# Pixel loads on ScalarE's queue and one chunk's scaling ahead of a group's square root, in two chained normalise-and-convolve layers

### What is the reference?

```python
# x: (32, 96, 128, 128) f32
def _gn(v, G=32, eps=1e-5):            # groups of 3 channels, per image
    m = jnp.mean(g, axis=(2, 3, 4), keepdims=True)
    s = jnp.var(g, axis=(2, 3, 4), keepdims=True)
    return ((g - m) / jnp.sqrt(s + eps)).reshape(v.shape)

# layer 0: 3x3 depthwise convolution; its weights come from the pooled input, per image
x = x + _L0_conv_ref(_gn(x), w1, gamma, beta, running_mean, running_var, w2, b2, bias)
# layer 1: 9x9 depthwise convolution, one kernel per channel
x = x + _L1_conv_ref(_gn(x), diff_metric)
```

### What was edited?

The four pixel loads of a step are issued by ACT in place of SyncE, each at a place of its own in ACT's order. ACT scales and rounds chunk 0 of channel `o` before the square root and the first two normalisations. PE's variance matmul stands one bank later. The low parts stay where they were: chunks 0 and 2 on POOL, chunk 1 on DVE.

```diff
     @block.sync
-        def load(v, k): ...
         def step(turn, j):
-            if w.real:
-                load(w, 3)
-            if o.real:
-                if o.c == 0:
-                    load_tables(o)
-                load(o, 0)
+            if o.real and o.c == 0:
+                load_tables(o)
             if a.real:
                 halo_copies(a, 1)
-            if o.real:
-                load(o, 1)
-            if a.real:
                 halo_copies(a, 2)
             if n.real:
                 load_taps(n)
             if b.real:
                 store(b)
-            if o.real:
-                load(o, 2)
             if n.real:
                 halo_copies(n, 0)
     @block.scalar
+        def load(v, k):
+            src = d["x_rows"][bass.ds(v.u, 1), :, XB * k:XB * (k + 1), :].rearrange("a h b w -> h (a b) w")
+            if k < SPLIT:
+                need(act, x_low[(k + 1) % SPLIT], v.u + (k == SPLIT - 1))
+                act.dma_start(raw[v.stage(k)][:], src).then_inc(raw_loaded[v.stage(k)], 16)
+            else:
+                need(act, conv0_quad, QUADS * v.u)
+                act.dma_start(x_full[:], src).then_inc(full_loaded, 16)
         def step(turn, j):
+            if o.real:
+                load(o, 0)
             if a.real:
                 pair(a, 4, a)
+            if w.real:
+                load(w, 3)
+            if a.real:
                 for k in (6, 7):
                     high(a, k)
+            if o.real:
+                scale_x(o, 0)
+                high_x(o, 0)
+                load(o, 1)
             if n.real:
                 if j % GC == GC - 1:
                     root(n)
                 normalise(n, 0)
                 normalise(n, 1)
             if o.real:
-                scale_x(o, 0)
-                high_x(o, 0)
                 scale_x(o, 1)
             if n.real:
                 pair(n, 0, n)
             if o.real:
                 high_x(o, 1)
+                load(o, 2)
             if w.real:
                 scale_x(w, 3)
     @block.tensor
                     conv1(a, i)
                 if i == 0 and scaling:
                     mean(n)
+                if i == 1 and scaling:
+                    var(n)
                 if w.real:
                     conv0(w, i)
-                if i == 0 and scaling:
-                    var(n)
                 if i == 0 and a.real:
                     turn(a, 6)
                     turn(a, 7)
```

More of the change, by code:

```diff
@@ L528, in _ @@
     def _(sp):
[L530 to L537, removed]
         def load_tables(v):
```

### What does the profiler show before the change?

One profiled execution on the slowest core, in us unless ns is written; L12 is line 12 of the kernel. 1 busy time (PEld: TensorE's weight loads), 2 busy tenths in 40 slices (PEclk: granted clock), 3 DMA queues, 4 the chain that ended last, 5 costly groups with the idle time before them and its releaser, 6 DMA issues.

```text
span 4644.4 us, 131280 instructions
## 1 busy us (share of the span) xinstructions
PE 3593.8 (77%) x49888; PEld 3410.4 (73%) x49888; DVE 3712.9 (80%) x5173; ACT 2470.0 (53%) x4940; POOL 2987.4 (64%) x1111
## 2 busy tenths in 40 slices
PE   0000369898988888888889988888888888998886
PEld 0000268888888888888888888888888888898875
DVE  8999578888788877787788878787778778787873
ACT  0000246666665666666666666566556566656642
POOL 1000397877777777777777777777777777777740
PEclk9999989999999999999999999999999999999998
DMA  9999326666666667666676667666666667766666
GB/s 402 428 428 428 105 65 142 159 163 162 156 157 154 161 157 162 155 158 155 160 163 162 157 157 164 146 156 157 155 148 159 151 159 168 165 155 156 159 137 154
DMA packets 648697, 834.41 MB, mean 180 GB/s; under 512 B 94016, under 2 KB 586272, under 8 KB 623424
## 3 DMA queue, kind: packets, MB, share of 16 engines
q1 hardware_dynamic: 647776, 824.39, 67.9%
q10 hardware_dynamic: 224, 0.70, 0.0%
HBM read 433.69 MB, written 202.46 MB: 137 GB/s over the span
## 4 chain that ended last, share of the span: by engine, by line
PE 32%; issue 21%; SPq 10%; POOL 9%; DVE 9%; DMA 5%; ACT 2%; DVEq 0%; POOLq 0%; ACTq 0%
PE p L912 16%; PE p L955 11%; POOL band L715 8%; SPq L565 7%; PE pt L922 3%; DMA halo_top<-tile_lo 3%; DVE bnp L776 3%; DMA raw<-in_x_dram 2%; DVE x1row L758 2%; DVE tile_lo L828 2%; SPq L557 1%; PE pw L889 1%; ACT tile_hi L653 1%; DVE strip L835 1%; ACT raw L625 1%
## 5 line engine op out<-in xcount | busy, mean ns | idle before, releaser
L715 POOL TENSOR_TENSOR band<-mask,wrow 128x1548 f32<-128x1548 f32 x768 | 2457.6, 3206 | 647.0 <-PE p L912 645.5
L912 PE MATMUL p<-x_hi,band 128*128 128x127 f16 (+1 forms) x13824 | 1346.6, 227 | 262.6 <-POOL band L715 225.7
L912 PEld LDWEIGHTS p<-x_hi,band 128*128 128x128 f16 x13824 | 1139.3, 102 | 270.0 <-POOL band L715 193.6
L912 PE MATMUL p<-x_lo,band 128*128 128x127 f16 (+1 forms) x6912 | 1275.5, 228 | 0.0
L955 PE MATMUL p<-taps_hi,tile_hi 128*128 128x192 f16 (+2 forms) x4224 | 1032.6, 249 | 140.4 <-DMA halo_top<-tile_lo 128.3
L625 ACT ACTIVATE raw<-raw,table 128x128 f32<-128x128 f32 x2304 | 916.9, 481 | 310.5 <-DMA raw<-in_x_dram 309.9
L828 DVE TENSOR_TENSOR tile_lo<-pt,tile_hi 128x512 f16<-128x512 f32 x768 | 514.0, 687 | 686.4 <-ACT tile_hi L653 685.0
L955 PE MATMUL p<-taps_lo,tile_hi 128*128 128x192 f16 (+2 forms) x4224 | 1029.4, 248 | 0.0
L955 PE MATMUL p<-taps_hi,tile_lo 128*128 128x192 f16 (+2 forms) x4224 | 992.6, 248 | 0.0
L653 ACT ACTIVATE tile_hi<-pt 128x512 f16<-128x512 f32 x768 | 448.9, 591 | 1005.0 <-PE pt L922 1004.6
L767 DVE STREAM_TRANSPOSE strip<-x1row 128x1024 f32<-128x1024 f32 x384 | 889.0, 2315 | 0.0
(11 more groups left out here) (138 smaller groups left out, 4275.5 us busy)
## 6 DMA issues: line engine op xcount, KB each, us to landing
piece<-in_x_dram SPq DMA_DIRECT2D x96, 2048.0 KB, 21.9
out_dram<-strip SPq DMA_DIRECT2D x384, 512.0 KB, 6.2
raw<-in_x_dram SPq DMA_DIRECT2D x288, 512.0 KB, 5.6
x_full<-in_x_dram SPq DMA_DIRECT2D x96, 512.0 KB, 4.4
halo_bottom<-tile_hi SPq DMA_DIRECT2D x192, 160.0 KB, 3.1
halo_top<-tile_hi SPq DMA_DIRECT2D x192, 160.0 KB, 3.3
halo_bottom<-tile_hi SPq DMA_DIRECT2D x384, 80.0 KB, 3.1
halo_top<-tile_hi SPq DMA_DIRECT2D x384, 80.0 KB, 2.6
```

The source lines that it names most:

```text
L715: nc.gpsimd.tensor_tensor(band_words(q).rearrange("p (n a j) -> p n a j", n=n, j=K0), t["mask0"][:].rearrange("p (a j) -> p a j", j=K0).un ...
L912: ins = nc.tensor.matmul(p0[q % 2][:, b, first:last], band, x[:, image, first + dx - 1:last + dx - 1], start=n == 0, stop=n == len(work) - 1)
```

### How fast was the old version?

| what | value |
| --- | --- |
| median of 3 runs (lowest, highest) | 4640.09 us (4637.02, 4645.68) |
| the profiled execution: its time, its span | 4646.96 us, 4644.4 us |
| mean granted clock of PE | 0.948 |
| busy, share of the span | PE 77%, DVE 80%, POOL 64%, ACT 53% |
| chain that ended last | PE 32%, issue 21%, SPq 10%, POOL 9%, DVE 9%, DMA 5%, ACT 2% |
| pixel chunk load (raw), issue, landing | 288 of 512 KB, 0.43 us median, 5.6 us median |
| last chunk's load (x_full), landing | 96 of 512 KB, 4.4 us median |
| stretch 2068 to 2105 us | PE 34.67 us busy of 37, clock 1.00 |
| stretch 2028 to 2068 us | PE 31.05 us busy of 40, clock 0.87 |

### What was expected?

Two channels of a group were taken to run at PE's pace, the third to stall; 4 to 7.5 us back in each of 32 groups gave 130 to 240 us, less about 20, so 4,450 us, 8 times in 10 between 4,385 and 4,560.

### Did it help?

The kernel now needs 2.6% less time.

The changed kernel takes 4527.66 us (median of 4 runs, 4513.6 to 4535.67) against 4642.89 us in the same comparison. The ratio is 0.9744, with a 95% interval of 0.9709 to 0.9778: faster by 2.6%, or 115 us. The profiled execution spans 4511.2 us; PE's mean granted clock is 0.97 against 0.948, DVE is busy 86% of the span against 80%, POOL 67% against 64%.

What follows compares the result with a forecast made beforehand.

Steps and rivals of the forecast that it cites:

- The stall's chain: Third channel of each group: late high part delays low part, fifth band and fifth bank's matmuls; PE waits about 7 us a group.
- The step that failed: After the group's root: scales still ready at 2044.7, ScalarE's first tile of the next channel near 2049.5, 4 us sooner.
- The variance's matmul a bank later: PE's variance matmul, once a group: standing a bank later returns below 1 us a group.
- The loads' move: Pixel loads from SyncE to ScalarE: brings little, costs ScalarE four issues of 0.4 us a channel; about 20 us taken off in all.
- the late landing of the second chunk: Plain channels: second load follows the first chunk's rounding and lands 5.6 us later, where ScalarE already idled 3.1 us.
- cost that was feared: On ScalarE: four load issues of 0.4 us a channel, and the second load landing 5.6 us later in plain channels.
- The route to slower: ScalarE's queue and later loads delay tiles by 2.5 us in each of 64 plain channels, giving 4,670 us; slower 0.07.
- The scaling's term: Scaling and rounding ahead of the root in each group's third channel: 4 to 7.5 us back, times 32, 130 to 240 us.

### Why was the prediction nearly right, and where it missed?

The forecast was 4,450 us, a gain of 190 us, with 4,385 to 4,560 as its range. The kernel came to 4,528 us, a gain of 115: the direction and the range held, the size was too large.

The main cause of the measured outcome has two sides. The chunk's scaling ahead of the square root removes the stall in which PE (TensorE) waited for GpSimd's fifth band, the weights of its fifth group of images: 225.9 us over the run before, 25.9 after. And it makes GpSimd busy exactly while VectorE makes the group's scales, which holds VectorE's 128x1 multiplications until GpSimd's instruction ends: the medians of three of them rose from 0.16 us to 0.69, 3.12 and 2.83. With these multiplications rewritten to read one tensor each, and nothing else changed, the kernel took 4,344 us in place of 4,528; with their form kept and GpSimd held back until the scales were ready, 4,331 us. The same rewriting in the kernel before gave nothing, 4,643 us.

The Trainium skill, SBUF — State Buffer, section Who interferes with whom, states this rule: a VectorE instruction with two SBUF inputs contends with a GpSimd instruction that reads SBUF. By that rule the traces agree: 0.16 us beside an idle GpSimd, 3.12 us where a GpSimd instruction was running when the second of these multiplications began (30 of 32 groups), and 0.21 us there with one tensor input.

The steps of the forecast, in order:

- The stall's chain was read correctly: high part, low part, fifth band, fifth bank. With the scaling moved alone, GpSimd's wait for the high part fell from 337.9 to 88.2 us and PE's for bands from 225.9 to 24.9.
- The step that failed: the time at which the scales are ready, 4.5 us after the root, was taken as unchanged, so that ScalarE's first tile of the next channel would come 4 us sooner. It came 1.9 us later: 15.3 us after the root in the median group, against 13.4. ScalarE's wait for the scales rose from 143.4 to 326.6 us over the run, and PE's wait for the normalisation behind it to 138.4 us. The forecast counted 130 to 240 us for this move. Alone it measured 16 us (4,627 us), and with the hold taken away 219 us (4,440 against 4,659 in that comparison). Without the hold the first tile came 9.4 us after the root, the 4 us of the forecast. So this term was sound for a kernel whose small operations stay at 0.16 us.
- The variance's matmul a bank later was put at under 1 us a group. It measured 64 us, 2 us a group (4,627 against 4,563). In the kernel with the scaling alone, 6 of 32 groups had the variance's multiplication held by a band as well, with steps of 51.2 to 54.1 us against 46.4; the kernel before had 5 such groups, which the forecast did not see. Above the median those six steps come to 39 us; after the matmul's move five held steps come to 13 us above theirs, which is 26 of the 64. The rest is about 1.1 us a group in the median step, 46.4 to 45.3.
- The loads' move was booked as a small cost, with the late landing of the second chunk taken off. It gained: 35 us (4,563 against 4,528), with intervals of the two ratios that lie just apart. The means of a group's three steps went from 45.7, 38.5 and 37.6 us to 45.3, 38.2 and 36.8, 1.6 us a group. Neither cost that was feared is seen: an issue of 0.39 us lay within a rounding of 1.06 us that ScalarE was doing at the time, and ScalarE's wait for chunk loads went from 319.7 to 251.8 us. Two things went with it: GpSimd's wait for the high part fell from 75.1 to 12.6 us, and the five held variance steps were gone, 13 us of the 35. PE's weight loads waited 104.3 us for VectorE's evictions with the loads on SyncE and 35.3 with them on ScalarE, but 48 of these 69 us came back as idle time before the same weight loads for which the profile shows no releaser. Which of the queue, the earlier issue or the order brings the gain was not tried.
- The route to slower, tiles delayed by 2.5 us in plain channels, did not happen: in the median, plain steps went from 38.4 and 37.3 us to 38.1 and 36.6.

Added in this order, the parts are 16, 64 and 35 us, which make the 115. The scaling's term was some 170 us too large (the middle of its range was 185), the variance's over 30 us too small and the loads' some 55 us too small (20 us had been taken off), so the errors partly cancelled and the total landed closer than its parts. That it fell into the range is in part luck: without the hold the changed kernel took 4,344 us, below the range's lower end of 4,385. The two smaller parts hardly depend on the hold: with the one-tensor chain they were together worth some 80 us by the two ratios, 0.9538 and 0.9367, against 99 us without it.

### What carries over to other kernels?

Filling an idle stretch changes what runs beside the engines that were busy in it. Before taking a neighbour's short critical chain as unchanged, look for VectorE operations with two tensor inputs in SBUF that GpSimd's new work will overlap: here an operation of 0.16 us became one of 3.1. Take the second factor of a per-partition product as a column operand, or keep GpSimd idle for those 2.6 us; either gave some 4% here. And test a part of a change together with the cure for what it uncovers: the move that measured 0.4% alone measured 4.6% so.

### What did the runs show of the hardware?

A held VectorE operation is recorded as busy, not as waiting: DVE's busy time rose from 3712.9 to 3862.3 us without an instruction more, and came back to 3685.1 us with the scales' chain in its one-tensor form. The mean or median duration of a tiny operation gives it away, a list of waits does not.

A one-tensor form is not always free. With the scaling moved alone, a `tensor_scalar` on 128x48 f32 elements, 0.26 us in the median, took up to 2.33 us beside a band, while the one on 128x1 stayed at 0.15 us in every group, as did those of the one-tensor chain at 0.21. The two differ in size and in stride, and no run separates these. The Trainium skill, SBUF — State Buffer, section Who interferes with whom, says that `tensor_scalar` can enter a two-port mode and then contends with GpSimd; that the 128x48 operation ran in that mode is argued from it, as no run here isolated it.

The hold goes both ways. In the changed kernel 95 of GpSimd's 192 low parts, of 128x1024 elements, began while VectorE's own low part, of two tensor inputs, was running, and took 3.10 to 3.14 us; the other 97 took 2.12 to 2.18. And a held operation can miss its turn: in the first group of the changed kernel a 128x1 multiplication took 9.83 us, through four GpSimd instructions that followed each other without a pause, and ended with the last of them.
